# Two-layer transformer on one core: weight slices' low parts on VectorE, work moved into the last attention pairs, 51 fill products

## The chip, the cores and the metric

The kernel runs on one NeuronCore of a Trainium2 chip. TensorE (PE) multiplies and transposes into eight PSUM banks (PB[0] to PB[7]), VectorE (DVE), ScalarE (ACT) and GpSimd (POOL) work on the results, and the queue of SyncE (SP) issues most transfers. Each engine takes its own instructions in order and waits on semaphores for the others. The metric is the device time of one execution in microseconds (us); lower is better.

## What is computed

Four sequences of 256 tokens (1024 tokens of 256 features) go through two layers, all in fp32:

```python
x = x + _L0_attn_ref(_layernorm(x), Wq, bq, Wk, bk, Wv, bv)      # 16 heads, 4 key groups, causal
x = x + _L0_ffn_ref(_layernorm(x), w_router, wg, wu, wd, sg, su, sd)
    # 2 of 8 experts for each token (sigmoid scores), plus 2 shared experts of width 640 for all tokens
x = x + _L1_attn_ref(_layernorm(x), Wq, bq, Wk, bk, Wv, bv, Wo, bo)
x = x + _L1_ffn_ref(_layernorm(x), Wg, W1, W2, W3, A1, B1, A2, B2, A3, B3)
    # silu(x W1 + lora) * (x W3 + lora), down by W2; each token picks 2 of 8 adapters of rank 32
```

## The kernel before

**Products in parts.** A product that has to keep fp32 precision is made of three matmuls of fp32r parts: high by high, low by high, high by low (`three`, L1330 to L1332). The high part of a tensor is a copy by ScalarE (`high`, L523), and the low part is source minus high part: on GpSimd for most weights (`low`, L385), on VectorE for activations (`low`, L838).

**Order.** Each engine's program is written out by hand. The 1024 tokens are two halves of 512. The stages are: attention of layer 1; the shared experts (`ffn0`) with the routing of tokens in between; the routed experts (`routed`, 23 tiles of 128 rows); attention of layer 2; the second feed-forward (`ffn1`).

**Attention** runs over eight pairs n = 0 to 7 (`B * G // 2`). In a pair, TensorE makes the scores, ScalarE takes their exponentials (L620), GpSimd zeroes what lies above the diagonal (L432, L448), TensorE makes the values (L1540, L1543), ScalarE copies them out (`values_out`, OTS), TensorE transposes them back (L1552, semaphore `ot_T`), and VectorE divides and adds them to X (`finish`, L925 to L932). The last maxima are taken two pairs ahead, so VectorE has less to do in pairs 6 and 7.

**From attention 1 to the shared experts.** The norm of a half is `ln_moments` (VectorE), `ln` (GpSimd: variance plus epsilon, then the power -0.5, L378 and L381) and `ln_norm` (VectorE, L852, into XN). `to_features` (L1349) transposes XN into PSUM with eight transposes, and `xt_high` (ScalarE) and `xt_low` (VectorE) write the parts XTh and XTl that all products of that half read. Half 0 has its moments already in pair 5, its power in pair 6 and its norm in pair 7, but it is transposed only after the attention. Then come the router's six products (`router(0, 0)`) and the first shared slice for half 0 (`gate_up(0)`, twelve products). Behind it TensorE transposes half 1, whose norm needs the last `finish`, and goes on with `router(0, 1)`, the logits to tokens, `gate_up(1)`, and `down(0)` once the router's exponential is there. The shared slices' weights WR are 768 columns each, in two buffers, and arrive at the start of the program; their parts WH (ScalarE, `w0_high`) and WL (GpSimd, `w0_low`) are made after the attention.

**Attention 2** begins with `keep_warm(40, PB[5])` (L1367): 40 products of the identity with itself, whose results nobody reads, while X comes back from DRAM and is normed. Their records come two to a product.

**The second feed-forward** runs 14 iterations, it = 0 to 13: seven slices f for each half c. An iteration has 54 products: 24 in `first_slot(it)`, 12 in `a2_second_and_down(it - 1)`, 12 in `second_slot(it)` (L1823) and 6 in `a2_first(it)`. A slice W1R has 1536 columns, in two buffers, and is split in two pieces: columns 0 to 1023 (products x1 and x3) and 1024 to 1535 (A2 and down). ScalarE makes W1H one iteration ahead (`w1_high`), and GpSimd makes W1L behind it (`w1_low`); `base(it)` waits for the first piece of both. Between the halves (it = 6 to 8) VectorE has some twenty operations to do for the adapters, and TensorE waits for it.

## Time and profile before

| | us |
|---|---|
| median of 3 runs | 720.4 (720.39 to 723.05) |
| the profiled execution | 717.57 |
| its span | 715.1 |
| TensorE busy in the span | 663.3 (93%) |
| VectorE, ScalarE, GpSimd busy | 371.7, 276.2, 200.1 |

The profiled execution is 2.8 us shorter than the median of the runs. TensorE is busy nearly everywhere, so what matters is where it is not, and where it works at the lower of its two clock levels. In the profile's rows "a:b" is a stretch in us from the span's start, and "[0.72 <-ACT OTS L635]" says that the engine idled 0.72 us before the row, and what ended that.

### The profile page before, as it was taken

Reading aid. Unit: us, or ns where it says so; the run is one execution under the profiler, and the core shown is the slowest. Engines: PE = TensorE matmul, PEld = TensorE weight load, DVE = VectorE, ACT = ScalarE, POOL = GpSimd, SP = SyncE. Lnnn points to the kernel's source line nnn. Section 1 sums busy time; section 2 is a strip of 40 time slices with the busy share of each in tenths; the row PEclk is TensorE's granted clock in tenths of the full one; section 3 lists DMA queues with packets and bytes.
Section 4 is the critical chain, followed back from the end, with each engine's and each line's share of the span. In section 5 each row is a group of like instructions: output and inputs, shape, how many; then the busy total and the mean of one; then the engine's idle time right before and its main releaser. Section 6 shows DMA issues by size and latency. Waiting matters only on the chain. (4 is left out here: it accounts for less than half of the span.)

```text
span 715.1 us, 11003 instructions
## 1 busy us (share of the span) xinstructions
PE 663.3 (93%) x4005; PEld 485.2 (68%) x4005; DVE 371.7 (52%) x859; ACT 276.2 (39%) x490; POOL 200.1 (28%) x236
## 2 busy tenths in 40 slices
PE   7999877999989999999997999998889999799996
PEld 6656645678856666666666656666578888588885
DVE  7656654753353333333325656857944446944445
ACT  4466635344321111212112566664553333233322
POOL 6123540267102112121223013570212232123320
PEclk9999989999999999999998999999999999999999
DMA  2700047573321212112116000010101212012200
GB/s 82 224 2 2 1 157 329 228 250 105 126 82 30 44 30 43 34 30 45 23 23 220 1 1 3 24 45 1 45 1 47 86 44 89 1 50 83 75 0 30
DMA packets 20595, 48.95 MB, mean 68 GB/s; under 512 B 2368, under 2 KB 13504, under 8 KB 20544
## 3 DMA queue, kind: packets, MB, share of 16 engines
q1 hardware_dynamic: 16464, 43.11, 17.5%
q0 software_dynamic: 4080, 5.15, 4.3%
q8 instruction: 34, 0.56, 0.3%
q14 instruction: 17, 0.14, 0.1%
HBM read 37.82 MB, written 10.43 MB: 67 GB/s over the span
## 5 line engine op out<-in xcount | busy, mean ns | idle before, releaser
L385 POOL TENSOR_TENSOR W1L<-W1R,W1H 128x1024 fp32r<-128x1024 f32 (+1 forms) x28 | 52.2, 1866 | 143.7 <-ACT W1H L523 143.7
L1728 PE MATMUL PB<-WE,XGT 128*128 x184 | 82.9, 593 | 0.4 <-issue 0.4
L897 DVE TENSOR_REDUCE MX<-PB 128x2 f32<-128x512 f32 (+1 forms) x96 | 60.6, 683 | 37.2 <-PE PB L1426 37.1
L498 POOL DMA_INDIRECT total<-RY,out_row x23 | 36.0, 1565 | 154.1 <-DVE RY L1181 154.1
L723 ACT ACTIVATE RHT<-PB 128x512 f32<-128x512 f32 x23 | 13.7, 597 | 140.3 <-PE PB L1771 140.3
L620 ACT ACTIVATE P<-PB 128x512 f32<-128x512 f32 x96 | 52.1, 595 | 24.8 <-PE PB L1503 20.8
L523 ACT ACTIVATE XKh<-XK 128x512 fp32r<-128x512 f32 x42 | 26.6, 633 | 82.8 <-DVE XK L1273 81.4
L1265 DVE TENSOR_TENSOR XM<-SK,PB 128x512 f32<-128x512 f32 x28 | 19.2, 686 | 71.8 <-PE PB L1332 38.0
L1778 PE MATMUL PB<-WE,RHT 128*128 x230 | 55.7, 389 | 0.8 <-ACT RHT L723 0.8
L1728 PEld LDWEIGHTS PB<-WE,XGT 128*128 128x128 f32 x184 | 33.3, 190 | 33.8 <-issue 33.7
L1778 PEld LDWEIGHTS PB<-WE,RHT 128*128 128x128 f32 x230 | 41.8, 190 | 12.5 <-issue 7.7
L432 POOL TENSOR_SCALAR_AFFINE_SELECT P<-P 128x256 f32<-128x256 f32 x64 | 26.9, 424 | 70.2 <-ACT P L620 68.3
L1173 DVE COPY RHT<-PB 128x128 f32<-128x128 f32 x23 | 6.7, 292 | 63.4 <-PE PB L1771 63.4
L1330 PE MATMUL PB<-XKh,W1H 128*128 128x512 f32 x84 | 33.2, 396 | 3.7 <-DVE XKl L838 1.6
L838 DVE TENSOR_TENSOR XKl<-XK,XKh 128x512 fp32r<-128x512 f32 x42 | 29.1, 692 | 12.9 <-ACT XKh L523 12.3
L1332 PE MATMUL PB<-XKl,W1H 128*128 128x512 f32 x84 | 32.8, 390 | 0.0
L1331 PE MATMUL PB<-XKh,W1L 128*128 128x512 f32 x84 | 32.7, 389 | 0.0
L1330 PE MATMUL PB<-XTh,WH 128*128 128x512 f32 x80 | 31.9, 399 | 0.5 <-ACT counts L688 0.5
L385 POOL TENSOR_TENSOR WL<-WR,WH 128x768 fp32r<-128x768 f32 x10 | 18.7, 1871 | 47.1 <-ACT WH L523 47.1
L1332 PE MATMUL PB<-XTl,WH 128*128 128x512 f32 x80 | 31.4, 392 | 0.0
L1331 PE MATMUL PB<-XTh,WL 128*128 128x512 f32 x80 | 31.3, 391 | 0.0
L1108 DVE TENSOR_TENSOR HM<-SG,PB 128x512 f32<-128x512 f32 x20 | 13.7, 687 | 32.1 <-PE PB L1332 24.9
(280 smaller groups left out, 1578.1 us busy)
## 6 DMA issues: line engine op xcount, KB each, us to landing
WE<-in_we SPq DMA_DIRECT2D x16, 960.0 KB, 7.6
W1R<-in_w SPq DMA_DIRECT2D x14, 768.0 KB, 4.2
WR<-in_w SPq DMA_DIRECT2D x10, 384.0 KB, 4.1
slots<-empty SPq DMA_DIRECT2D x1, 2990.0 KB, 12.4
XG<-slots SPq DMA_DIRECT2D x23, 130.0 KB, 2.0
X<-in_x SPq DMA_DIRECT2D x4, 256.0 KB, 3.8
total<-X SPq DMA_DIRECT2D x1, 1024.0 KB, 5.2
X<-total SPq DMA_DIRECT2D x4, 256.0 KB, 3.5
```

The lines of the kernel that those rows point to most:

```text
L385: g.tensor_tensor(dst, src, f32(hi), ALU.subtract).then_inc(sem(then), 1)
L432: g.affine_select(out=v, in_=v, compare_op=ALU.is_ge, fill=0.0, base=0, pattern=[[0, 2], [1, 128]], channel_multiplier=-1).then_inc(sem("z ...
L498: g.indirect_dma_start(out=total0, out_offset=bass.IndirectOffsetOnAxis(ap=out_row[:, i % 4:i % 4 + 1], axis=0), in_=RY[:, i % 2, :], in_o ...
L523: a.activation(dst, src, ACT.Copy).then_inc(sem(then), 1)
L620: a.activation(dst(slot), src, ACT.Exp, scale=D ** -0.5).then_inc(sem("exp"), 1)
L838: v.tensor_tensor(dst, src, f32(hi), ALU.subtract).then_inc(sem(then), 1)
L897: v.tensor_reduce(out_(slot), bank_view(PB[A_BANKS[(2 * unit + slot) % 4]][:]), axis=AX.X, op=ALU.max)\
L1330: mm(out_, wh, xh, start=start, stop=False)
L1331: mm(out_, wl, xh, start=False, stop=False)
L1332: return mm(out_, wh, xl, start=False, stop=stop)
L1728: last = mm(PB[3 * (j % 2) + n][:], XGT[:, j % 2, kt, :], cols_of(ev, kt * WGU + n * 512, 512), start=kt == 0, stop=kt == KT - 1)
L1778: last = mm(PB[7][:, 128:128 + H], RHT[:, i % 2, k, :], cols_of(before, KT * WGU + k * H, H), start=k == 0, stop=k == IT0 - 1)
```

## The change

Five things are moved or altered; nothing else in the computation is.

- In attention 1, `w0_high(0)` and `w0_high(1)` on ScalarE go into pairs 4 and 5, and `w0_low(0)` and `w0_low(1)` on GpSimd to the start of pairs 5 and 7.
- Half 0's norm on VectorE goes from pair 7 into pair 6. Its eight transposes go into pair 7, before the last two groups of values, and write PB[4] and PB[5] in place of PB[0] and PB[1]. `xt_high` of half 0 goes ahead of ScalarE's last copy of values, `xt_low` of half 0 ahead of VectorE's last `finish`.
- `keep_warm` of attention 2 makes 51 products in place of 40.
- In the second feed-forward the low parts W1L of slices 2 to 13 are made by VectorE: the first piece behind the XKl of slot 0, the second behind the XKl of the sum. Slices 0 and 1 stay on GpSimd.
- The definitions of the helpers move with them.

```diff
-            return PB[4 + 2 * h + kt if n == 3 else 6 + kt if n == 1 and h == 1 else KT * h + kt]
+            return PB[4 + 2 * h + kt if n == 3 else (6 if h else 4) + kt if n == 1 else KT * h + kt]
...
                     if l == 0 and n == 6:
 
                         ln(1, (0,))
+                    if l == 0 and n in (5, 7):
+                        w0_low((n - 5) // 2)
...
-            w0_low(0)
-            w0_low(1)
             ln(1, (1,))
...
-            for it in range(1, NIT1):
-                w1_low(it)
+            w1_low(1)
...
+                    if l == 0 and n in (4, 5):
+                        w0_high(n - 4)
...
+                    if l == 0 and n == 7:
+                        xt_high(1, (0,))
                 values_out(B * G // 2 - 1)
...
-            w0_high(0)
-            w0_high(1)
-            xt_high(1)
+            xt_high(1, (1,))
...
+                    if l == 0 and n == 6:
+                        ln_norm(1, 0)
                     if l == 0 and n == 7:
-                        ln_norm(1, 0)
+                        xt_low(1, (0,))
                 finish(B * G // 2 - 1)
...
-            xt_low(1, (0,))
...
+            def w1_low(it, p):
+                cl, users, per = W1_PARTS[p]
+                dve.wait_ge(sem("w1_lo"), 4)
+                dve.wait_ge(sem("w1_hi"), 2 * it + p + 1)
+                if it >= 2:
+                    dve.wait_ge(sem(users), per * (it - 1))
+                low(W1L[:, it % 2, cl], W1R[:, it % 2, cl], W1H[:, it % 2, cl], "w1_lo")
...
                         low(XKl[:, k, :], XK[:, k, :], XKh[:, k, :], "x2_lo")
+                        if k == 0 and 2 <= it + 1 < NIT1:
+                            w1_low(it + 1, 0)
...
                     low(XKl[:, 2, :], XK[:, 2, :], XKh[:, 2, :], "x2s_lo")
+                    if 2 <= it + 1 < NIT1:
+                        w1_low(it + 1, 1)
...
-                keep_warm(40 if l else 16, PB[5])
+                keep_warm(51 if l else 16, PB[5])
...
+                    if l == 0 and n == 7:
+
+                        pe.wait_ge(sem("max"), 48)
+                        to_features(1, 0)
                     values(2 * n)
...
             attention(0)
-            to_features(1, 0)
             router(0, 0)
```

TensorE at the end of attention 1, before: the last scores, two groups of values, their transposes back (OTS), half 0's transposes (XNP), the router.

```order
L1500 MATMUL PB<-QS,KS 128x512 [waits exp] x2
L1503 MATMUL PB<-NM,HOT 128x256 x4
L1540 MATMUL PB<-P_64,VAP 17x256 [waits zeroed,att]
L1540 MATMUL PB<-P_64,VAP 17x256 x3
L1543 MATMUL PB<-P_54,VAP 17x128 x4
L1540 MATMUL PB<-P_64,VAP 17x256 [waits zeroed]
L1540 MATMUL PB<-P_64,VAP 17x256 x3
L1543 MATMUL PB<-P_54,VAP 17x128 x4
L1552 MATMUL PB<-ident,OTS 128x128 [waits ot_in]
L1552 MATMUL PB<-ident,OTS 128x128 x3
L1349 MATMUL PB<-ident,XNP 128x128 [waits xn]
L1349 MATMUL PB<-ident,XNP 128x128 x7
```

The same place in the changed kernel:

```order
L1514 MATMUL PB<-QS,KS 128x512 [waits exp] x2
L1517 MATMUL PB<-NM,HOT 128x256 x4
L1363 MATMUL PB<-ident,XNP 128x128 [waits xn,max]
L1363 MATMUL PB<-ident,XNP 128x128 x7
L1554 MATMUL PB<-P_64,VAP 17x256 [waits zeroed,att]
L1554 MATMUL PB<-P_64,VAP 17x256 x3
L1557 MATMUL PB<-P_54,VAP 17x128 x4
L1554 MATMUL PB<-P_64,VAP 17x256 [waits zeroed]
L1554 MATMUL PB<-P_64,VAP 17x256 x3
L1557 MATMUL PB<-P_54,VAP 17x128 x4
L1566 MATMUL PB<-ident,OTS 128x128 [waits ot_in]
L1566 MATMUL PB<-ident,OTS 128x128 x3
```

The eight transposes of XNP moved up past sixteen products of values and four transposes; the router now follows the transposes of OTS directly.

VectorE at the same place, before: `finish(6)`, half 0's norm, `finish(7)`, XTl of half 0, half 1's moments.

```order
L925 RECIPROCAL rden<-PB 128x2x8 [waits ot_T]
L927 TENSOR_TENSOR XNP<-PB,rden 128x2x128 [waits dve_step]
L932 TENSOR_TENSOR X<-X,XNP 128x2x128 [waits att]
L852 TENSOR_SCALAR XNP<-X,meanvar,rstd 128x256 [waits ln_rstd]
L852 TENSOR_SCALAR XNP<-X,meanvar,rstd 128x256 x3
L925 RECIPROCAL rden<-PB 128x2x8 [waits ot_T]
L927 TENSOR_TENSOR XNP<-PB,rden 128x2x128 [waits dve_step]
L932 TENSOR_TENSOR X<-X,XNP 128x2x128 [waits att]
L838 TENSOR_TENSOR XTl<-PB,XTh 128x512 [waits xt_hi] x2
L844 BN_STATS stats<-X 128x6 [waits x_att0]
```

The same place in the changed kernel, from half 0's norm on:

```order
L853 TENSOR_SCALAR XNP<-X,meanvar,rstd 128x256 [waits ln_rstd]
L853 TENSOR_SCALAR XNP<-X,meanvar,rstd 128x256 x3
L926 RECIPROCAL rden<-PB 128x2x8 [waits ot_T]
L928 TENSOR_TENSOR XNP<-PB,rden 128x2x128 [waits dve_step]
L933 TENSOR_TENSOR X<-X,XNP 128x2x128 [waits att]
L839 TENSOR_TENSOR XTl<-PB,XTh 128x512 [waits xt_hi] x2
L926 RECIPROCAL rden<-PB 128x2x8 [waits ot_T]
L928 TENSOR_TENSOR XNP<-PB,rden 128x2x128 [waits dve_step]
L933 TENSOR_TENSOR X<-X,XNP 128x2x128 [waits att]
L845 BN_STATS stats<-X 128x6 [waits x_att0]
```

The norm now stands ahead of `finish(6)` and XTl ahead of `finish(7)`, so that the moments of half 1 follow `finish(7)` directly.

VectorE between the halves of the second feed-forward, at it = 7, before: slot 0 (XM, XK, XKl), the first half's last additions to X, slot 1.

```order
L1265 TENSOR_TENSOR XM<-SK,PB 128x512 [waits silu1,x3_mm]
L1273 TENSOR_TENSOR XK<-XM,RW 128x512 [waits x2s_hi,x2m,spread_in]
L838 TENSOR_TENSOR XKl<-XK,XKh 128x512 [waits x2_hi]
L1008 TENSOR_TENSOR X<-X,PB 128x256 [waits dt_T1]
L1008 TENSOR_TENSOR X<-X,PB 128x256
L1008 TENSOR_TENSOR X<-X,PB 128x256 [waits dt_T1]
L1008 TENSOR_TENSOR X<-X,PB 128x256
L1265 TENSOR_TENSOR XM<-SK,PB 128x512 [waits silu1,x3_mm]
```

The same place in the changed kernel:

```order
L1275 TENSOR_TENSOR XM<-SK,PB 128x512 [waits silu1,x3_mm]
L1283 TENSOR_TENSOR XK<-XM,RW 128x512 [waits x2s_hi,x2m,spread_in]
L839 TENSOR_TENSOR XKl<-XK,XKh 128x512 [waits x2_hi]
L839 TENSOR_TENSOR W1L<-W1R,W1H 128x1024 [waits x3_mm,w1_hi,w1_lo]
L1011 TENSOR_TENSOR X<-X,PB 128x256 [waits dt_T1]
L1011 TENSOR_TENSOR X<-X,PB 128x256
L1011 TENSOR_TENSOR X<-X,PB 128x256 [waits dt_T1]
L1011 TENSOR_TENSOR X<-X,PB 128x256
L1275 TENSOR_TENSOR XM<-SK,PB 128x512 [waits silu1,x3_mm]
```

The low part of slice 8's first piece stands ahead of the four additions and of slot 1's XM.

## Rows read from the trace of the kernel before

**Rows 1.** The page, busy time of each engine: us, share of the span, instructions.

```profile
PE 663.3 (93%) x4005; PEld 485.2 (68%) x4005; DVE 371.7 (52%) x859; ACT 276.2 (39%) x490; POOL 200.1 (28%) x236
```

**Rows 2.** Timeline of TensorE, seam after attention 1: start, us, instruction, idle before and releaser.

```profile
95.36 0.62 PE L1540 MATMUL PB<-P,VAP 128*17 128x256 f32 x8 [0.17 <-POOL P L448]
...
96.73 0.63 PE L1540 MATMUL PB<-P,VAP 128*17 128x256 f32 x8 [0.53 <-POOL P L432]
...
98.30 0.66 PE L1552 MATMUL PB<-ident,OTS 128*128 128x128 f32 x4 [0.72 <-ACT OTS L635]
98.79 1.04 PE L1349 MATMUL PB<-ident,XNP 128*128 128x128 f32 x8
102.49 0.59 PE L1330 MATMUL PB<-XTh,wrh 128*8 128x512 f32 x1 [2.66 <-DVE XTl L838]
...
105.01 0.60 PE L1330 MATMUL PB<-XTh,WH 128*128 128x512 f32 x1
...
107.96 1.04 PE L1349 MATMUL PB<-ident,XNP 128*128 128x128 f32 x8
110.66 0.40 PE L1330 MATMUL PB<-XTh,wrh 128*8 128x512 f32 x1 [1.66 <-DVE XTl L838]
...
111.82 0.39 PE L1332 MATMUL PB<-XTl,wrh 128*8 128x512 f32 x1
...
117.82 0.50 PE L1330 MATMUL PB<-HH,WH 128*128 128x512 f32 x1 [1.31 <-ACT rt L696]
```

**Rows 3.** Timeline of VectorE, pairs 5 to 7 and the seam.

```profile
81.74 0.42 DVE L932 TENSOR_TENSOR X<-X,XNP 128x256 f32<-128x256 f32 x1
...
99.74 1.41 DVE L932 TENSOR_TENSOR X<-X,XNP 128x256 f32<-128x256 f32 x1
...
102.27 1.39 DVE L844 BATCH_NORM_STATS2 stats<-X 128x6 f32<-128x256 f32 x4
...
105.56 1.38 DVE L852 TENSOR_SCALAR XNP<-X,meanvar,rstd 128x256 f32<-128x256 f32 x4 [1.49 <-POOL rstd L381]
```

**Rows 4.** Timeline of ScalarE at the seam.

```profile
98.14 1.57 ACT L523 ACTIVATE WH<-WR 128x768 fp32r<-128x768 f32 x2
```

**Rows 5.** Timeline of GpSimd, pairs 5 and 7 and the seam.

```profile
77.59 0.90 POOL L432 TENSOR_SCALAR_AFFINE_SELECT P<-P 128x256 f32<-128x256 f32 x2 [0.90 <-ACT P L620]
...
92.02 0.90 POOL L432 TENSOR_SCALAR_AFFINE_SELECT P<-P 128x256 f32<-128x256 f32 x2 [2.74 <-ACT P L620]
...
99.06 3.76 POOL L385 TENSOR_TENSOR WL<-WR,WH 128x768 fp32r<-128x768 f32 x2 [2.38 <-ACT WH L523]
```

**Rows 6.** Stretches of 1 us: busy of PE, PEld, DVE, ACT, POOL; granted clock; DMA share, GB/s.

```profile
90.00:91.00 1.00, 1.00 (x10) 0.81 (x6) 0.00 (x0) 0.00 (x0) 0.00 (x0) 0.50 0.00 0
...
103.00:104.00 1.00, 1.00 (x4) 0.26 (x3) 0.96 (x7) 0.00 (x0) 0.00 (x0) 0.50 1.03 430
```

**Rows 7.** Timeline of TensorE at the start of attention 2.

```profile
375.21 9.09 PE L1367 MATMUL PB<-ident 128*128 128x128 f32 x80
...
387.54 1.09 PE L1349 MATMUL PB<-ident,XNP 128*128 128x128 f32 x8 [3.24 <-DVE XNP L852]
...
390.72 0.77 PE L1330 MATMUL PB<-XTh,wqh 128*128 128x512 f32 x1 [2.08 <-ACT XTh L523]
```

**Rows 8.** Timelines of VectorE and of GpSimd in it = 6.

```profile
594.21 0.69 DVE L838 TENSOR_TENSOR XKl<-XK,XKh 128x512 fp32r<-128x512 f32 x1 [0.70 <-ACT XKh L523]
597.56 0.69 DVE L1265 TENSOR_TENSOR XM<-SK,PB 128x512 f32<-128x512 f32 x1 [2.65 <-PE PB L1823]
...
595.21 2.40 POOL L385 TENSOR_TENSOR W1L<-W1R,W1H 128x1024 fp32r<-128x1024 f32 x1 [5.32 <-ACT W1H L523]
```

**Rows 9.** Timelines of TensorE, ScalarE and GpSimd between the halves.

```profile
626.01 0.47 PE L1330 MATMUL PB<-XTh,W1H 128*128 128x512 f32 x1 [0.91 <-issue]
...
622.41 1.04 ACT L523 ACTIVATE W1H<-W1R 128x1024 fp32r<-128x1024 f32 x1
...
623.53 2.38 POOL L385 TENSOR_TENSOR W1L<-W1R,W1H 128x1024 fp32r<-128x1024 f32 x1 [21.26 <-ACT W1H L523]
```

More of the change, by code:

```diff
@@ L419, in ab_low, with w0_low @@
                 low(ABl[:, half_cols], ABR[:], ABh[:, half_cols], "ab_lo")
+            def w0_low(it):
+                pool.wait_ge(sem("w0_hi"), it + 1)
+                if it >= 2:
+                    pool.wait_ge(sem("d0_mm"), 2 * (it - 1))
+                low(WL[:, it % 2, :], WR[:, it % 2, :], WH[:, it % 2, :], "w0_lo")
             def causal_zeros(l):
@@ L467, in _ @@
             causal_zeros(0)
-            def w0_low(it):
-                pool.wait_ge(sem("w0_hi"), it + 1)
-                if it >= 2:
-                    pool.wait_ge(sem("d0_mm"), 2 * (it - 1))
-                low(WL[:, it % 2, :], WR[:, it % 2, :], WH[:, it % 2, :], "w0_lo")
-            w0_low(0)
-            w0_low(1)
             ln(1, (1,))
@@ L656, in softmax, with w0_high @@
                     replicated(l, REP_IN_STEPS.get((n, "end"), ()))
+                    if l == 0 and n == 7:
+                        xt_high(1, (0,))
                 values_out(B * G // 2 - 1)
+            def w0_high(it):
+                act.wait_ge(sem(f"w0_in{it % 2}"), 16 * (it // 2 + 1))
+                if it >= 2:
+                    act.wait_ge(sem("d0_mm"), 2 * (it - 1))
+                high(WH[:, it % 2, :], WR[:, it % 2, :], "w0_hi")
             select(0)
@@ L667, in _ @@
             softmax(0)
-            def w0_high(it):
-                act.wait_ge(sem(f"w0_in{it % 2}"), 16 * (it // 2 + 1))
-                if it >= 2:
-                    act.wait_ge(sem("d0_mm"), 2 * (it - 1))
-                high(WH[:, it % 2, :], WR[:, it % 2, :], "w0_hi")
-            w0_high(0)
-            w0_high(1)
-            xt_high(1)
+            xt_high(1, (1,))
             for c in range(NC):
@@ L1238, in lora_masked @@
                         v.tensor_tensor(dst[:, w, k, et, :], f32(src[:, w, et, :]), m, ALU.mult).then_inc(sem("ma"), 1)
+            def w1_low(it, p):
+                cl, users, per = W1_PARTS[p]
+                dve.wait_ge(sem("w1_lo"), 4)
+                dve.wait_ge(sem("w1_hi"), 2 * it + p + 1)
+                if it >= 2:
+                    dve.wait_ge(sem(users), per * (it - 1))
+                low(W1L[:, it % 2, cl], W1R[:, it % 2, cl], W1H[:, it % 2, cl], "w1_lo")
             xt_low(3, (0,))
```

## The prediction

> **What bounds the kernel now.** The page's busy times say that TensorE works in 93% of the span [rows 1], so a saving counts only where TensorE is idle, or where it works at the lower of its two clock levels. I read the timeline of TensorE for idle time with its releaser, then the timelines of the releasing engines, then the granted clock in stretches of 1 us. The chain of waits covers only the last hundred us, so it does not help for the seams. Three places bear on the change.
>
> *The seam after attention 1.* The last values wait 0.53 us for GpSimd, then TensorE waits 0.72 us for the copy OTS, transposes OTS and half 0, and idles 2.66 us for XTl. Only at 102.49 does the router start. It and part of the first shared slice run cold: the router's six steps take 105.01 - 102.49 = 2.52 us, 0.42 each, where the second router takes (111.82 - 110.66) / 5 = 0.23 [rows 2]. The granted clock there is 0.50, that is 1.2 GHz in place of 2.4 [rows 6]. Half 1's transposes start at 107.96 [rows 2], although VectorE had its norm at 105.56 + 1.38 = 106.94 [rows 3]: TensorE was late by 1.02 us. From 107.96 to `down(0)` at 117.82 everything hangs on half 1.
>
> *The start of attention 2.* The 40 fill products end at 375.21 + 9.09 = 384.30; TensorE idles 3.24 us, transposes, idles 2.08 us and starts the projections at 390.72 [rows 7].
>
> *Between the halves of the second feed-forward.* TensorE idles 0.91 us before `base(8)` at 626.01; the cause that the profile calls "issue" is W1L, which GpSimd finishes at 623.53 + 2.38 = 625.91 [rows 9].
>
> **The seam after attention 1, part by part.** Two ScalarE copies of WR (1.57 us together [rows 4]) and two GpSimd subtractions (3.76 us, 1.88 each [rows 5]) leave the seam. In pair 5 GpSimd idled 0.90 us before its first zeroing, so that zeroing ends about 1.0 us later; its values wait for the next group, which I take to absorb this. In pair 7 it idled 2.74 us [rows 5], more than 1.88: nothing. If such a cover were gone, the last values would pay up to 1.88. Half 0's norm moves into VectorE's idle time of pair 6: nothing.
>
> The eight transposes, about 0.9 us net (1.04 in their row), now stand ahead of the last two groups of values. Those waited 0.17 and 0.53 us for GpSimd [rows 2], so only about 0.2 to 0.4 us is added; I take 0.2. ScalarE's two XTh copies fall between the last exponentials and OTS, where TensorE still works on the values. `ot_T` comes at about 99.2 in place of 99.0.
>
> Half 1's chain is what is late next. After `finish(7)` VectorE no longer makes XTl (1.2 us), and its last addition, which took 1.41 us beside GpSimd's subtraction against 0.42 in pair 5, takes 0.42 again [rows 3]. The moments start at 99.2 + 1.2 = 100.4 in place of 102.27, 1.87 earlier, so the norm ends at 106.94 - 1.87 = 105.07. TensorE, warm, needs six and twelve products of 0.23 from 99.1: done at 103.2, ahead of the norm. Half 1's transposes start at 105.1 in place of 107.96: **-2.85 us**.
>
> What the Trainium skill says bears on the 1.41: "SBUF — State Buffer", section "SBUF: two separate sides", has VectorE and GpSimd share one port pair as an exclusive lock, the one that starts first keeping it for its whole instruction. The trace agrees here (1.41 against 0.42), and by it VectorE's own W1L would meet no lock, since GpSimd is then idle.
>
> Against that stands the clock. TensorE now idles from 103.2 to 105.1 and again from about 106.0 to 107.8. The trace shows 0.50 after the similar idle of 2.66 us [rows 2, 6], so I expect a cold stretch again, but now on half 1's router: six steps cost 6 x (0.42 - 0.23) = 1.1 us. `gate_up(1)` behind it has 1.31 us of cover before `down(0)` [rows 2]. Between 0 and 1.1, and some way into the slice, I take +0.7. The seam: **-2.1 us**, from -2.85 to 0.
>
> **51 fills.** A fill took 9.09 / 40 = 0.227 us, so eleven more take 2.5 us and end at 386.8, 0.7 us before the transposes at 387.54 [rows 7]: no cost. If X came 1 us earlier they would cost 0.3. What they can bring is clock: the twelve projections from 390.72 ran cold, at 0.42 us a step, which costs 12 x 0.19 = 2.3 us. But the idle 2.08 us before them stays [rows 7], and that alone is near the 2.66 us after which the clock fell at the other seam. Between 0 and -2.3 I take **-0.5**, nearer to nothing for that reason.
>
> Another rule of the skill speaks against both of these places: "TensorE: Matmul & The Clock Gate", "Part 4: PE-mode transpose", says that transposes do not count as matmuls do for keeping the clock high. No row here separates the two. By it the eight transposes would not bridge the gap behind the fills, and the time would be that of the second rival.
>
> **W1L on VectorE.** 24 subtractions go from GpSimd to VectorE. The nearest row is XKl, 0.69 us for 512 columns [rows 8]; 1024 columns take up to twice that, I take 1.2, GpSimd 2.40. In it = 6 XKl ends at 594.9 and ScalarE's W1H about 595.1, so W1L ends at 596.3. XM stands behind it in VectorE's queue and is released at 597.56 after 2.65 us of idle time: hidden, with 1.2 us left. The second piece (0.69) ends about 601.8; it pushes the adapters' AL by about 0.3 us, which waits for ScalarE give back. Other iterations are alike, and there TensorE never waits: nothing. In it = 7 W1H ends at 622.41 + 1.04 = 623.45 [rows 9], W1L at 624.7 in place of 625.91, and `base(8)` starts at about 624.9. The four additions and XM stand behind it and are 1.5 us later, so XM ends about 626.7; TensorE asks for it after twelve products, 624.9 + 2.75 = 627.6. The cover is 0.9 us. **-1.1 us**, from -1.2 to +0.3 if the cover is gone. That GpSimd's lock no longer holds VectorE up brings nothing elsewhere, as those delays were hidden.
>
> **Sum.** -2.1 - 0.5 - 1.1 = -3.7 us. Against the profiled execution, 717.57, this gives 713.9; but it lies 2.8 below the median 720.4, which is what the comparison uses: 720.4 - 3.7 = 716.7 us.
>
> **Rivals.**
>
> *The clock stays high at both seams.* For it: the moved transposes and the fills shorten the idle stretches. Against: about 2 us of idle time remain at each. -2.85 - 2.3 - 1.1 = -6.25: 714.2 us.
>
> *The fills bring nothing, and half 1's router and slice run cold.* The seam then gives -2.85 + 1.1 + 0.5 = -1.2, W1L gives -1.1, the fills 0: 718.1 us. For it: the 2.08 us before the projections stays.
>
> *The gain is hidden.* Pair 7 or half 1's logits wait for something else, and the seam gives nothing; only about -1 from W1L: 719.4 us. This includes that the parts moved into the pairs don't find the idle time that the trace shows.
>
> *Slower.* The clock is already low when the moved transposes start and stays low to `gate_up(1)`. It was 0.50 at 90 to 91, in pairs 6 and 7 [rows 6], so this is near. Then pair 7's end is about 1.7 us later, the eighteen products take 7.6 us in place of 4.1 and end near 108.5, so half 1's transposes start 0.5 us later than before; its router adds 1.1 and its slice 12 x 0.19 - 1.31 = 1.0, the transposes 0.5. That is +3.1; with -1.1 from W1L the sum is +2.0: 722.4 us. It decides from the point where TensorE reaches the half 1 transposes after 107.96.
>
> **How the numbers follow.** Chances: forecast 0.48, high clock 0.13, fills without effect 0.20, hidden 0.10, slower 0.09. Single runs of the kernel before differ by 2.7 us, and each case is that much blurred. The range reaches from the high-clock case to the hidden one and its blur: 713.8 to 720.2. A measurement of this kernel tells about 0.5%, 3.6 us, from no change. The forecast lies on that edge: 0.25 of its 0.48 beyond it, all of the high-clock case, and a little of the others by blur: faster 0.43. Slower by as much only in the upper part of the last case: 0.03. Same: 0.54.
>
> **What would show it.** Right: in the changed kernel half 1's transposes start about 2.8 us earlier, the router follows the transposes of OTS with less than 0.5 us of idle time, and VectorE's last addition takes 0.42. The granted clock shows a stretch of 0.50 in half 1's router rather than in half 0's. At the start of attention 2 the idle time before the transposes is 0.7 us, and the row of clock under the projections shows what the fills bought. Between the halves `base(8)` has no wait of 0.9 us, and a W1L of 1024 columns takes 1.2 us on VectorE. Wrong: idle time of TensorE before the last values (zeroing late), XM waiting behind W1L, or half 1's transposes waiting for TensorE and not for the norm.

## The result, and the profile after

| | kernel before | changed kernel |
|---|---|---|
| median | 720.4 us (9 runs, 720.18 to 723.44) | 716.55 us (9 runs, 714.01 to 718.45) |
| profiled execution | 717.57 us | 714.01 us |
| its span | 715.1 us | 712.3 us |
| its granted clock | 0.988 | 0.987 |

The ratio is 0.9944, 95% interval 0.9925 to 0.9964. The interval lies wholly below 1, so the changed kernel is faster here, by 0.56%, a small gain far inside 2%. The forecast was 716.7 us.

The two profiled executions differ by 3.56 us, 2.8 of it inside the span. The page's busy times of the changed kernel answer to [rows 1]:

```profile
PE 665.7 (93%) x4027; PEld 488.5 (69%) x4027; DVE 394.0 (55%) x883; ACT 276.2 (39%) x490; POOL 155.3 (22%) x212
```

The 24 subtractions have changed sides (VectorE 859 to 883 instructions, GpSimd 236 to 212), and they are cheaper there: GpSimd works 44.8 us less, VectorE 22.3 us more. TensorE's busy time rose by 2.4 us. Eleven fills are 2.5 us, but busy time also changes with the clock, so this is no check of them.

**The seam after attention 1.** TensorE's timeline, to hold against [rows 2] (start, us, instruction, idle before and releaser):

```profile
94.35 0.98 PE L1514 MATMUL PB<-QS,KS 64*128 64x512 f32 x2
...
95.50 1.09 PE L1363 MATMUL PB<-ident,XNP 128*128 128x128 f32 x8
...
98.74 0.66 PE L1566 MATMUL PB<-ident,OTS 128*128 128x128 f32 x4 [0.72 <-ACT OTS L634]
99.15 0.48 PE L1344 MATMUL PB<-XTh,wrh 128*8 128x512 f32 x1
...
105.39 1.09 PE L1363 MATMUL PB<-ident,XNP 128*128 128x128 f32 x8 [1.86 <-DVE XNP L853]
108.15 0.58 PE L1344 MATMUL PB<-XTh,wrh 128*8 128x512 f32 x1 [1.67 <-DVE XTl L839]
...
110.23 0.63 PE L1346 MATMUL PB<-XTl,wrh 128*8 128x512 f32 x1
...
111.54 1.02 PE L1666 MATMUL PB<-ident,LT 8*128 8x8 f32 x8 [0.68 <-ACT LT L535]
...
127.90 0.23 PE L1701 MATMUL PB<-pick,earlier 128*128 128x128 bf16 x1 [0.78 <-DVE pick L1042]
```

Half 0's router follows the transposes of OTS with no wait (99.15, before 102.49), and half 1's transposes start at 105.39 in place of 107.96. Now they wait 1.86 us for the norm, where before they stood behind TensorE's own work. But half 1's router takes six steps of 0.42 us, which [rows 2] show at 0.23. (A step is the time from one start to the next. The duration in such a row is longer, as products overlap: 0.39 at 2.4 GHz and 0.63 at 1.2 GHz.) The granted clock in stretches of 1 us (busy of PE, PEld, DVE, ACT, POOL; clock; DMA share, GB/s), to hold against [rows 6]:

```profile
107.00:108.00 1.00, 0.00 (x0) 0.00 (x0) 1.00 (x2) 0.62 (x2) 0.00 (x0) 0.50 0.97 407
...
115.00:116.00 1.00, 1.00 (x3) 0.78 (x3) 0.71 (x2) 1.00 (x1) 0.00 (x0) 0.50 0.97 390
117.00:118.00 1.00, 1.00 (x6) 0.80 (x5) 0.00 (x0) 0.99 (x2) 0.00 (x0) 1.00 1.02 421
```

TensorE is at 1.2 GHz from 106.5 to 116.8, where the kernel before was from 102 to 105.4. The clock falls as the transposes end, ahead of the second idle stretch. VectorE's timeline of the same place, against [rows 3]:

```profile
88.34 3.36 DVE L853 TENSOR_SCALAR XNP<-X,meanvar,rstd 128x256 f32<-128x256 f32 x4
...
100.18 0.43 DVE L933 TENSOR_TENSOR X<-X,XNP 128x256 f32<-128x256 f32 x1
100.64 1.41 DVE L845 BATCH_NORM_STATS2 stats<-X 128x6 f32<-128x256 f32 x4
...
103.95 1.38 DVE L853 TENSOR_SCALAR XNP<-X,meanvar,rstd 128x256 f32<-128x256 f32 x4 [1.48 <-POOL rstd L381]
```

The last addition takes 0.43 in place of 1.41. The norm that moved to pair 6 takes 3.36 us where the one at the seam takes 1.38. In the kernel before, half 0's norm took 1.73 in pair 7. One of the four instructions makes most of the difference (changed kernel, tile XNP from 88 to 92: shortest, median and longest in ns, first and last start):

```profile
L853 DVE TENSOR_SCALAR XNP<-X,meanvar,rstd x4: 487/603/1904, 88.3 to 89.8; 128x256 f32<-128x256 f32 x4
```

GpSimd's timeline shows what ran beside it, against [rows 5]:

```profile
88.87 0.86 POOL L439 TENSOR_SCALAR_AFFINE_SELECT P<-P 128x256 f32<-128x256 f32 x2
89.70 1.85 POOL L385 TENSOR_TENSOR WL<-WR,WH 128x768 fp32r<-128x768 f32 x1
92.07 0.89 POOL L439 TENSOR_SCALAR_AFFINE_SELECT P<-P 128x256 f32<-128x256 f32 x2 [0.52 <-ACT P L619]
```

The longest, 1.90 us, is the last: it starts at 89.8, just behind the start of the subtraction of WL (89.70), and ends at 91.70, just behind its end (91.55).

**The start of attention 2**, TensorE's timeline against [rows 7]:

```profile
373.86 11.55 PE L1381 MATMUL PB<-ident 128*128 128x128 f32 x102
386.30 1.09 PE L1363 MATMUL PB<-ident,XNP 128*128 128x128 f32 x8 [0.89 <-DVE XNP L853]
...
389.62 0.58 PE L1344 MATMUL PB<-XTh,wqh 128*128 128x512 f32 x1 [2.23 <-ACT XTh L522]
```

The idle time before the transposes is down from 3.24 to 0.89 us. The 2.2 us before the projections stay, and behind them the clock is still low:

```profile
392.00:393.00 1.00, 1.00 (x4) 0.71 (x4) 0.00 (x0) 0.63 (x1) 0.67 (x1) 0.50 0.00 0
```

**Between the halves of the second feed-forward**, TensorE's timeline against [rows 9]:

```profile
621.78 0.47 PE L1344 MATMUL PB<-XKh,W1H 128*128 128x512 f32 x1 [0.71 <-ACT W1H L522]
...
623.25 0.39 PE L1344 MATMUL PB<-XTh,W1H 128*128 128x512 f32 x1
```

The product of XTh and W1H that waited 0.91 us at 626.01 follows here with no idle time. VectorE's timeline, the kernel before first, then the changed one, has XM on both sides of this place (the first row of each fence and the last):

```profile
620.38 0.68 DVE L1265 TENSOR_TENSOR XM<-SK,PB 128x512 f32<-128x512 f32 x1
...
631.84 0.69 DVE L1265 TENSOR_TENSOR XM<-SK,PB 128x512 f32<-128x512 f32 x1 [3.26 <-PE PB L1332]
```

```profile
618.67 0.68 DVE L1275 TENSOR_TENSOR XM<-SK,PB 128x512 f32<-128x512 f32 x1
...
621.83 1.23 DVE L839 TENSOR_TENSOR W1L<-W1R,W1H 128x1024 fp32r<-128x1024 f32 x1 [0.31 <-ACT W1H L522]
624.30 0.68 DVE L1275 TENSOR_TENSOR XM<-SK,PB 128x512 f32<-128x512 f32 x1
...
628.98 0.69 DVE L1275 TENSOR_TENSOR XM<-SK,PB 128x512 f32<-128x512 f32 x1 [0.55 <-PE PB L1346]
```

That stretch took 11.46 us and takes 10.31: 1.15 us saved.

Read along both timelines, the lead of the changed kernel in us is: -0.40 at the projections of attention 1 (behind: 17.80 against 17.40, in code that is the same, since the very first fills took 6.37 against 5.84 us), 1.35 at the counts (127.90 against 129.25), 1.35 at the fills (373.86 against 375.21), 1.76 behind the projections of attention 2 (396.96 against 398.72), 1.71 at it = 6 and 2.86 behind `base(8)`. So in these two executions the seam brought 1.75, the fills 0.41, W1L 1.15 inside the span. The time outside the span fell too: 717.57 - 715.1 = 2.5 us before, 714.01 - 712.3 = 1.7 us after. No term of the prediction had that.

### The profile page after: what moved, and what is told of

Its sections match the earlier page's. It is cut to its first block and busy times, and to the rows that moved or that the text cites. A ratio compares the mean times of both kernels' runs of the same rounds, so it can differ in the third digit from the quotient of the medians.

```text
span 712.3 us, 11048 instructions
## 1 busy us (share of the span) xinstructions
PE 665.7 (93%) x4027; PEld 488.5 (69%) x4027; DVE 394.0 (55%) x883; ACT 276.2 (39%) x490; POOL 155.3 (22%) x212
## 5 line engine op out<-in xcount | busy, mean ns | idle before, releaser
L724 ACT ACTIVATE RHT<-PB 128x512 f32<-128x512 f32 x23 | 13.7, 597 | 140.3 <-PE PB L1789 140.3
L1110 DVE TENSOR_TENSOR HM<-SG,PB 128x512 f32<-128x512 f32 x20 | 13.7, 687 | 33.2 <-PE PB L1346 24.9
L1154 DVE TENSOR_TENSOR RH<-RS,PB 128x512 f32<-128x512 f32 x23 | 15.8, 688 | 20.9 <-ACT RS L710 20.9
```

## The experiments

Twelve kernels ran, four at a time on the same chip with the kernel before: runs 1 to 4, 5 to 8 and 9 to 12, on three chips. A comparison tells some 0.2 to 0.3% (1.4 to 2.0 us), because the executions of one kernel lie 2 to 8 us apart. So each was also read by landmarks of its trace, which repeat to 0.1 us when the clock does. A trace shows one execution only; where means over the executions say something else, both are given, the means with their standard error.

**1. The seam alone**: W1L back on GpSimd, 40 fills.

```diff
-                keep_warm(51 if l else 16, PB[5])
+                keep_warm(40 if l else 16, PB[5])
-            w1_low(1)
+            for it in range(1, NIT1):
+                w1_low(it)
```

(and no `w1_low` on VectorE).

> The changed kernel with the other two parts undone: 40 fills, and W1L of all slices on GpSimd. Theory of the sum (each part has a term of its own): half 1's transposes start 2.9 us earlier than in the kernel before when counted from the last scores of pair 7, and about 1.2 us of that is given back by half 1's router and slice at 1.2 GHz; base(8) keeps its 0.9 us of idle time. Median 1.7 us below the kernel before, ratio about 0.9976. Rival, the clock cancels the seam: what the clock takes back is all of it, ratio 1.000 within 0.001. Rival, the seam is worth more because in other runs the clock stays high: 2.9 us, ratio 0.996.

Measured: 718.09 us, before 718.75, ratio 0.998 (0.9956 to 1.0004). The mean is 0.9 +- 0.6 us below that of before. In the trace the stretch from the OTS transposes to the counts takes 29.17 us, before 30.95: 1.78 saved, as in the changed kernel.

**2. W1L on VectorE alone**, everything else as before.

> The kernel before with one part of the change: W1L of slices 2 to 13 on VectorE. Theory: nothing changes in the loop, where TensorE never waits, and base(8) loses its 0.9 us wait; 1.1 us, ratio 0.9984, with an iteration still 12.37 us long. Rival, the port: VectorE is held up by GpSimd in all iterations, and the gain is spread over the loop: an iteration gets shorter, over 1.5 us in all, ratio under 0.998. Rival, VectorE's queue: XM behind W1L is late and an iteration gets longer; ratio at or above 1.000.

Measured: 716.14, ratio 0.9967 (0.9942 to 0.9991), 2.6 us below the median of before, more than twice the 1.1 expected. Inside the span the stretch around `base(8)` took 10.31 us again, and an iteration away from it 12.37 or 12.38 us, as before, so the rival of a gain spread over the loop is out although the ratio lies where it put it. The rest is partly outside: the kernel's time less its span is 1.70 to 1.80 us in all 12 runs, while it is 2.40 to 2.51 in all 33 of before and 2.40 to 2.50 in all 12 of the seam alone. That is 0.7 us which goes with W1L and nothing else. The remaining 0.7 is within the comparison's error. Run 3 over run 1, which differ by the same move and share the seam, is 1.0 +- 0.6 us.

**3. The changed kernel with 40 fills.**

```diff
-                keep_warm(51 if l else 16, PB[5])
+                keep_warm(40 if l else 16, PB[5])
```

> The changed kernel with 40 fill products in place of 51. Theory: the fills cost nothing and shorten the stretch at 1.2 GHz a little; without them the median is about 0.5 us above the changed kernel (716.6 to 717.1), ratio to the kernel before 0.9951 against 0.9944. In the profile the twelve projections at the start of attention 2 all run cold. Rival, they do nothing: the same as the changed kernel within 0.2 us. Rival, they do more over many runs than in the one profile: 1.5 to 2.3 us, ratio 0.9965 to 0.9976.

Measured: 716.63, ratio 0.9983 (0.9963 to 1.0004). The changed kernel itself gave 0.9975 (run 7), though on another chip, so the eleven fills are worth nothing that the time can tell. Its trace, TensorE at attention 2:

```profile
374.11 9.09 PE L1381 MATMUL PB<-ident 128*128 128x128 f32 x80
...
386.45 1.97 PE L1363 MATMUL PB<-ident,XNP 128*128 128x128 f32 x8 [3.24 <-DVE XNP L853]
...
389.88 0.77 PE L1344 MATMUL PB<-XTh,wqh 128*128 128x512 f32 x1 [1.46 <-ACT XTh L522]
```

Here the transposes ran at the low clock (1.97 us against 1.09), so the low clock began ahead of them. This kernel differs from run 2's by the seam alone, on the same chip, and its mean is 0.5 +- 0.6 us higher, where the trace of the seam promises 1.8 lower. The clean measure is on VectorE, from the start of half 0's BATCH_NORM_AGGREGATE (384.23 in the kernel before) to that of the second copy of projections (SCALAR_TENSOR_TENSOR into stgl, 396.72 there): 12.49, 12.05, 12.63 and 12.07 us in the four traces with 40 fills, and 11.96, 12.08, 12.66, 12.51, 12.48, 12.37 and 11.50 in the seven with 51 and nothing behind the transposes. The means are 12.31 and 12.22: 0.1 us.

**4. The clock at the seam**: fill products where TensorE idles on both sides of half 1's transposes.

```diff
+                        fill(8, PB[1])
                         to_features(1, 1)
+                        fill(7, PB[1])
                         router(0, 1)
```

> The changed kernel with fill products (identity by identity, as in keep_warm, into PB[1]) in the two idle stretches of the seam: 8 ahead of half 1's transposes (1.8 us in 1.9 us of idle time) and 7 between them and half 1's router (1.6 us in 1.7 us). Theory that the clock takes back 1.2 us of the seam: the router and the slice of half 1 run at 2.4 GHz, median about 1.2 us below the changed kernel (715.4), ratio 0.9928. Rival, the transposes themselves let the clock fall whatever stands around them: no gain, or a loss of up to 0.3 us where a fill is in the way, ratio 0.9944 to 0.9950.

Measured: 713.79, ratio 0.9935 (0.9911 to 0.9959). TensorE's timeline:

```profile
102.07 1.95 PE L1671 MATMUL PB<-ident 128*128 128x128 f32 x16
...
104.08 1.09 PE L1363 MATMUL PB<-ident,XNP 128*128 128x128 f32 x8
105.02 1.73 PE L1671 MATMUL PB<-ident 128*128 128x128 f32 x14
106.84 0.39 PE L1344 MATMUL PB<-XTh,wrh 128*8 128x512 f32 x1
...
109.07 0.66 PE L1666 MATMUL PB<-ident,LT 8*128 8x8 f32 x8 [0.68 <-ACT LT L535]
...
125.43 0.23 PE L1705 MATMUL PB<-pick,earlier 128*128 128x128 bf16 x1 [0.84 <-DVE pick L1042]
```

and a stretch of its clock:

```profile
107.00:108.00 1.00, 1.00 (x6) 0.35 (x4) 0.00 (x0) 0.00 (x0) 0.00 (x0) 1.00 1.06 445
```

From the start of half 1's router to the logits' transposes it is 109.07 - 106.84 = 2.23 us, in the changed kernel 111.54 - 108.15 = 3.39. From the transposes of OTS to the counts it is 27.99 against 29.16. So the low clock cost 1.17 us of the path, and the fills take all of it back. The times fall by more than that and than the 1.2 expected: the mean is 2.8 +- 0.5 us below that of run 3 on the same chip, which has the same seam and eleven fills fewer at attention 2. The traces do not show where the rest comes from.

**5. Slice 8's first W1L on GpSimd again**, the other 23 subtractions on VectorE (the semaphore waits that keep the order are changed to match, here and in run 6).

```diff
             w1_low(1)
+            w1_low(8, (0,))
...
                         if k == 0 and 2 <= it + 1 < NIT1:
-                            w1_low(it + 1, 0)
+                            if it + 1 != 8:
+                                w1_low(it + 1, 0)
```

> The changed kernel, but the first lower part of slice 8 (the one in front of base(8), between the halves) is made on GpSimd again; all others stay on VectorE. Theory of the place: all that W1L on VectorE brings inside the span lies at base(8), so this one of 25 moved instructions takes it all back: TensorE waits about 0.9 to 1.1 us there again, and XM of iteration 8 comes that much later against the end of gate_up(7). Span +1.0 +- 0.2 us over the changed kernel, ratio to before about 0.996. Rival (the gain is spread over the iterations, or comes from ScalarE's or GpSimd's other work): no wait at base(8), span within 0.2 us of the changed kernel. The time outside the span: if it depends on how many GpSimd instructions there are or when its last one ends (here about 625 us), the theory expects it to stay near 1.75 us for a GpSimd that ends 85 us ahead of the end.

Measured: 716.76, ratio 0.9972 (0.9951 to 0.9992). TensorE's, VectorE's and GpSimd's timelines:

```profile
624.96 0.47 PE L1347 MATMUL PB<-XTh,W1H 128*128 128x512 f32 x1 [0.89 <-issue]
```

```profile
619.32 0.68 DVE L1277 TENSOR_TENSOR XM<-SK,PB 128x512 f32<-128x512 f32 x1
...
630.77 0.69 DVE L1277 TENSOR_TENSOR XM<-SK,PB 128x512 f32<-128x512 f32 x1 [2.65 <-PE PB L1349]
```

```profile
622.48 2.38 POOL L385 TENSOR_TENSOR W1L<-W1R,W1H 128x1024 fp32r<-128x1024 f32 x1 [113.93 <-ACT W1H L524]
```

One instruction of the 24 that moved (the expectations speak of 25) brings the wait back (0.89 us) and the stretch is 11.45 us again. All that W1L gives inside the span is at this place. The time does not tell it from the changed kernel, as 1.1 us is under the comparison's error. The time outside the span stays at 1.70 to 1.83.

**6. The last slice's W1L on GpSimd**, so that GpSimd works until shortly before the end.

```diff
             w1_low(1)
+            w1_low(NIT1 - 1)
...
-                        if k == 0 and 2 <= it + 1 < NIT1:
+                        if k == 0 and 2 <= it + 1 < NIT1 - 1:
                             w1_low(it + 1, 0)
...
-                    if 2 <= it + 1 < NIT1:
+                    if 2 <= it + 1 < NIT1 - 1:
                         w1_low(it + 1, 1)
```

> The changed kernel, but both lower parts of the last slice (13) are made on GpSimd, near the end of the run. Theory of the late end: the kernel time minus the span was 2.41 to 2.51 us wherever GpSimd worked until 25 us ahead of the end, and 1.70 to 1.83 us wherever it had ended by 600 us; if what counts is how late GpSimd ends, two instructions bring it back to 2.45 us. Theory of the number: if it is the number of GpSimd's instructions or waits (25 fewer), it stays at 1.75 to 1.8. In the span nothing changes by either (the loop has slack for 1.2 us on that part): span within 0.2 us of the changed kernel at the same clock.

Measured: 715.57, ratio 0.9959 (0.994 to 0.9979), span of the profiled run 712.7. The time outside the span is 1.72 to 1.81. So it does not hang on how late GpSimd ends.

**7. The changed kernel on the same chip.**

> The changed kernel unaltered, on the same chip as the parts. If the parts add, its mean lies at before minus 2.5 us (W1L alone) minus the seam and fills (0.9 us): 715.5 us, ratio 0.9952. Rival (the parts don't add, since the clock's low time differs by chip and run): within 0.2% of the kernel with 40 fills, 0.998, or below 0.994. Time outside the span 1.75 us by both.

Measured: 716.74, ratio 0.9975 (0.9955 to 0.9996), outside the span 1.70 to 1.79. The sum of the parts, 715.5, missed it by 1.2 us, within the error of either. This is the second measurement of the change, and it finds a smaller one: 1.9 us by the medians (718.66 to 716.74), 2.3 +- 0.6 by the means, where the first had 3.85. The changed kernel took the same time in both (716.55 and 716.74); it is the kernel before that was slower in the first, with 720.4 in 9 executions against medians of 718.66 to 718.82 in 96 executions on three chips. Whether that lies in the chip or in so few executions is not known. In this profiled execution half 1's router ran at the full clock (rows of 0.39 to 0.40 us) with the same 1.85 us of idle time before the transposes, and the stretch to the counts took 28.00 us. So the low clock at the seam comes in some executions and not in others.

**8. The gaps, and 8 more fill products at attention 2.**

```diff
                 to_features(2 * l, 0)
+                if l:
+                    for i in range(8):
+                        mm(PB[5][:, 0:128], ident[:], ident[:], start=True, stop=True)
                 qkv(l, 0, 0)
```

> The changed kernel with 8 fill products ahead of half 1's transposes and 7 behind them (as in the run before this), and 8 more behind the transposes of attention 2's first half, in the 2.2 us in which TensorE waits for their copy. Theory (what is left of the low clock near 390 us comes from that idle time): the projections of attention 2 run at 0.43 us a step and not 0.63 from the first one, 1.5 to 2.0 us less than with the two gaps alone: median 712.0, ratio 0.991. Rival (the clock is already low when the idle time begins, or the fills come too late to matter): same as with the two gaps, 713.8, or up to 0.3 us later.

Measured: 711.75 (6 executions), ratio 0.9894 (0.9866 to 0.9922), the fastest of all: 6.9 us below the kernel before and 5.0 below the changed kernel on the same chip. Its projections start at 388.53, and behind the first one (0.47) their rows have 0.39 to 0.40 us, a step of 0.23. (The 0.43 in the expectation is a step at the low clock, the 0.63 the duration of a row there.)

**9. 24 tiny memsets on GpSimd.**

```diff
             w1_low(1)
+            for i in range(24):
+                g.memset(spare[:, i:i + 1], 0.0)
```

> The changed kernel with 24 memsets of one column each on GpSimd behind its last work (near 600 us), into a tile that nobody reads. The time outside the span was 2.46 us with W1L on GpSimd (25 subtractions more there) and 1.74 to 1.76 us with it on VectorE, also where GpSimd worked until near the end. Theory of the number (that time grows with the length of GpSimd's own list of instructions): 24 more bring it back to 2.2 to 2.5 us. Rival (it hangs on waits, on semaphores, or on something else that the move changes): it stays at 1.75 us. Span unchanged by both.

Measured: 715.73, ratio 0.9954 (0.9928 to 0.998). GpSimd has 236 instructions again, as in the kernel before, and the time outside the span is still 1.70 to 1.80. The theory of the number falls too. It was tested with memsets that wait for nothing; the number of waits was not varied.

**10. Only the 8 fills ahead of half 1's transposes.**

```diff
+                        fill(8, PB[1])
                         to_features(1, 1)
                         router(0, 1)
```

> The changed kernel with the 8 fill products ahead of half 1's transposes alone, and none behind them. Theory: TensorE falls to 1.2 GHz in the 1.67 us behind the transposes only because of the 1.86 us of idle time ahead of them, which leaves two gaps with just transposes between; with the first one filled half 1's router runs at 0.39 to 0.40 us a step in most runs: mean time outside of the low clock within 2 us of the kernel with both gaps filled, time 714.5. Rival (the second gap is enough): as the changed kernel, 716.7, with six or more steps at 0.63 us in half 1's router.

Measured: 714.28, ratio 0.9934 (0.9908 to 0.996). TensorE's timeline:

```profile
103.63 1.95 PE L1671 MATMUL PB<-ident 128*128 128x128 f32 x16
...
105.64 1.09 PE L1363 MATMUL PB<-ident,XNP 128*128 128x128 f32 x8
...
108.40 0.39 PE L1344 MATMUL PB<-XTh,wrh 128*8 128x512 f32 x1 [1.67 <-DVE XTl L839]
```

With the 1.67 us of idle time left in place the router runs at the full clock (rows of 0.39), and the stretch takes 27.99 us. In the mean over its executions TensorE is at the low level for 13.7 us of the span (span times (1 - granted clock) / 0.5); it is 23.0 and 24.0 in the two series of the changed kernel and 13.1 with both gaps filled, but also 17.9 in run 9, whose memsets add nothing to TensorE's work. The mean is 1.3 +- 0.6 us below that of run 9 on the same chip. So filling the first gap is enough. The second alone was not filled in any run, so this does not show that it would not do as well.

**11. Only the 8 fills at attention 2**, the added lines of run 8 on the changed kernel.

> The changed kernel with the 8 fill products behind the transposes of attention 2's first half alone. If the two places add up, it is worth what the run with both had over the one with the gaps: 2.5 us less than the changed kernel's 716.8, so 714.3, ratio 0.9935; the projections of attention 2 at 0.39 to 0.40 us a step from the first one. Rival (the low clock at attention 2 follows on what the seam left): under 1 us.

Measured: 714.48, ratio 0.9933 (0.9908 to 0.9958), 2.3 us below the changed kernel of run 7, which ran on another chip. TensorE's timeline:

```profile
388.12 1.09 PE L1363 MATMUL PB<-ident,XNP 128*128 128x128 f32 x8 [1.17 <-DVE XNP L853]
389.05 1.95 PE L1574 MATMUL PB<-ident 128*128 128x128 f32 x16
391.45 0.47 PE L1344 MATMUL PB<-XTh,wqh 128*128 128x512 f32 x1 [0.46 <-issue]
391.77 0.39 PE L1345 MATMUL PB<-XTh,wql 128*128 128x512 f32 x1
```

The projections run at the full clock from the first. The VectorE stretch of run 3 takes 10.47 us here, 11.34 in run 8 and 10.91 in run 12: a mean of 10.91 against 12.22 with 51 fills alone, so 8 products behind the transposes give 1.3 us where 11 ahead of them gave 0.1. By the means over the executions it is 2.5 +- 0.6 against run 7, again more than the landmarks say.

**12. The seam undone, with W1L on VectorE, 51 fills and the 8 of attention 2**: run 2's kernel with the added lines of run 8 and

```diff
-                keep_warm(40 if l else 16, PB[5])
+                keep_warm(51 if l else 16, PB[5])
```

> W1L on VectorE, 51 fill products and the 8 of attention 2, but the seam after attention 1 as in the kernel before (half 1's transposes behind the last pair, first slices' parts behind the attention). Against the run before this one it prices the move at the seam alone. Theory (the move saves 2.9 us of idle TensorE and gives 1.2 us of it back at half 1's router when the clock falls there, which it does in most runs, and 6.8 us more of low clock in the mean at 0.15 to 0.3 us each): 0.5 to 1.5 us slower than that run, 715.3. Rival (the move brings its full 2.9 us): 717.2. Rival (the low clock takes all of it): the same time or less, 714.0.

Measured: 715.88, ratio 0.9958 (0.993 to 0.9986). The mean is 1.4 +- 0.8 us above that of run 11, below the full 2.9. With the two other pairs that differ by the seam alone, 0.9 +- 0.6 gained in run 1 and 0.5 +- 0.6 lost in run 3 against run 2, the move without fills in its gaps gained 0.5 +- 0.4 us in the mean weighted by the errors, and not the 1.8 of the traces. In each pair the kernel with the move spends more time at the low level: 25.8 us against 19.0, 25.9 against 17.8, 19.1 against 11.4. (Here and in run 10, the time at the low level is worked out from an execution's granted clock.) In straight lines through the 96 executions of the kernel before, chip by chip, 1 us more at the low level goes with 0.24 to 0.27 us more of span; whether the longer low stretch is what takes the gain back is not shown. With fills in the gaps (and 51 in place of 40 ahead of attention 2), run 4 is 2.2 +- 0.6 us below run 2. Half 0's router is cold here as in the kernel before:

```profile
102.74 0.59 PE L1341 MATMUL PB<-XTh,wrh 128*8 128x512 f32 x1 [2.67 <-DVE XTl L837]
```

**The seam over all traces**, from the OTS transposes to the first product of the counts:

| seam | traces | stretch, us |
|---|---|---|
| as before | before, 2, 12 | 30.95, 31.04, 31.11 |
| moved, low clock from the first step or two of half 1's router | changed, 1, 3, 11 | 29.16, 29.17, 29.17, 29.17 |
| moved, low clock from its third step or so | 5, 6, 9 | 28.82, 28.82, 28.93 |
| moved, full clock | 7 | 28.00 |
| moved, fills in the gaps | 4, 8, 10 | 27.99, 28.00, 27.99 |

In the traces the move is worth 1.8 us up to the counts at the low clock and 2.95 at the full one. How long the low clock lasts does not matter to this stretch: in run 1 it lasted from 108.2 to 111.7 and in the changed kernel from 106.5 to 116.8, with the same 29.17 us. Only the router lies on the path; the shared slice behind it has cover: from the logits' transposes to the counts it is 16.36 or 16.37 us in all fourteen traces, at either clock.

## Why the prediction came out right, point by point

The time (716.55 for 716.7) and the profiled sum (714.01 for 713.9) agree with the forecast to 0.15 us, but not every term did, and part of the agreement is luck. The forecast is 720.4 less 3.7. Run 7 found the change worth 1.9 to 2.3 us against a kernel before of 718.66; from such a median the same sum would have given 715.0 for the 716.74 of that chip. By the 0.5% that the prediction names, the first comparison (0.56%) lies just beyond no change and the second (0.25%) within it. The mechanisms stand on the landmarks below, the size of the whole does not.

- **Half 1's transposes 2.85 us earlier: right.** 2.57 on the clock of the trace, 2.95 once the 0.38 us is counted by which pair 7 starts later. The releaser is the norm, as forecast, with 1.86 us of idle time.
- **The last addition back to 0.42, W1L's 1.2 us on VectorE, no wait at `base(8)`: right** (0.43, 1.23, none). GpSimd was idle beside the addition and beside W1L. The rule named ahead from the Trainium skill, "SBUF — State Buffer", section "SBUF: two separate sides", agrees with these rows.
- **The seam's +0.7 given back: mis-sized.** It was 1.2 us on the path: the whole router cold, the upper bound of 1.1 and a little more, in four of the eight traces with the move and no fills in its gaps; in three it was 0.8 to 0.9 and in one 0. I halved it without a row that says so; where idle time of this kind had already brought the low clock at this seam, the bound was the better value. The net of the seam was -1.8 by the traces, forecast -2.1, but only -0.5 +- 0.4 by the times of the three pairs. Run 4 shows the cause of the 1.17 us: without the idle time they are gone. The shared slice, which I let add some cost, adds nothing up to the counts. The sum had no term for what the times lose beyond them, and no trace shows where that is.
- **51 fills -0.5: mis-sized.** The two profiled executions differ by 0.41 there, which looks like a hit, but over eleven traces it is 0.1, and the time does not tell 40 from 51. The reason given for staying near nothing, the 2 us left behind the transposes, is borne out by run 11: with fills there the projections run at the full clock.
- **W1L -1.1, all at `base(8)`: right**, 1.15, and run 5 shows that it is one instruction of 24. XK beside GpSimd's W1L took 1.27 us at 625.19 in the kernel before and 0.69 in the changed one; this was hidden, as forecast. XM in the loop kept 1.12 us of slack, forecast 1.2.
- **Outside the span: missed.** The sum had no term for it, and W1L's move takes 0.7 us there. The cause is open: runs 5, 6 and 9 rule out how late GpSimd ends and how many instructions it has.
- **The norm in pair 6 for nothing: right on the path, wrong in its size.** It took 3.36 us, not the 1.73 of the kernel before, beside GpSimd's zeroing and the WL of the second slice, which the change put next to it. By the same section of the Trainium skill, whichever of the two engines starts first holds the port pair for its whole instruction and the other waits. The 1.90 us of its last instruction fit this, as they lie over the 1.85 us of that subtraction; no run took the subtraction away. The norm ends at 91.70 and is needed at 95.50, so 3.8 us of cover hid it.
- **The extra 0.2 us on pair 7's last values:** 98.74 - 94.35 = 4.39 us from the scores of pair 7 to the transposes of OTS, against 98.30 - 93.97 = 4.33: under 0.1. The moved transposes stood in time that was idle.

Of the rivals, the clock high at both seams (714.2 us) did not happen by itself but can be had: fills in both places give 711.75. The second rival, fills without effect and half 1's router and slice cold, came closest in mechanism: the fills gave 0.1 us, and the router ran cold in seven of the eight traces, wholly or from its third step. Its slice ran cold in most of them, but at no cost up to the counts. Its gain, 2.3 us, is the one that run 7 found; its time of 718.1 was missed by the same high baseline. No run separates the transposes from the idle time around them, so it stays open whether they hold the clock up. The slower case did not begin: the low clock of pairs 6 and 7 (89 to 93) ended before the moved transposes at 95.50. That the gain is hidden is excluded by the landmarks as far as the counts; by the times of the pairs most of the seam's part is not seen unless its gaps are filled. By the traces the misses of the sum, 0.3 at the seam and 0.4 at the fills on one side, 0.7 outside the span on the other, cancelled. A right total is no proof of its terms.

**Why single executions differ by 2 to 8 us** is in part in the same traces. The clock is low at a handful of places, and not at the same ones in each execution. Run 3's execution was low at 206 and at 480, where the changed kernel's had 1.00. In stretches of 1 us of run 3:

```profile
206.00:207.00 1.00, 1.00 (x2) 0.34 (x1) 0.14 (x1) 0.00 (x0) 0.00 (x0) 0.50 1.03 351
480.00:481.00 1.00, 1.00 (x16) 0.40 (x8) 0.00 (x0) 0.00 (x0) 0.92 (x1) 0.50 0.00 0
```

Against the changed kernel's timeline of VectorE it fell back by 1.6 us at each (from 1.35 ahead to 0.25 behind, and from 0.26 to 1.85 behind). That is as much as a whole term of this change.

## What to carry to other kernels

When a step is moved to close an idle stretch of TensorE, look at the stretches that are left around it: the next step on the path may take over the low clock, and its whole cost at 1.2 GHz is the number to put into the sum. Which gap the cheap products belong into has to be tried. Ahead of attention 2, eight behind the transposes did what eleven more before them did not; at the seam, eight before the transposes were enough, with 1.67 us of idle time left behind them. Landmarks of the trace, which repeat to 0.1 us, tell where a part acts when the time itself spreads by several us; what it is worth in all needs many executions of a pair that differs by that part, and a baseline of more than a few executions.

## What the runs showed of the hardware that was not expected

- The kernel's time less its span was 2.40 to 2.54 us in every run with all W1L on GpSimd (the kernel before and run 1) and 1.70 to 1.83 in every run with them on VectorE, even with one or two back or with 24 memsets more. What makes the 0.7 us is open.
- The same code under the same idle time (1.85 and 1.86 us before the transposes) ran half 1's router at either level of the clock in different executions; with that idle time filled it ran at the full level in all three profiled executions, also with the 1.67 us behind the transposes left (run 10).
- A norm of four instructions took 3.36 us on VectorE beside two kinds of GpSimd work, 1.73 beside the zeroing alone, and 1.38 at the seam with GpSimd idle.
- Fills saved more by the mean times than on the landmarks: 2.8 +- 0.5 against 1.17 us at the seam, 2.5 +- 0.6 against 1.3 at attention 2. Where the rest arises is open.
